# Exponential and SwiGLU product kept in PSUM, squares made by ScalarE and summed by VectorE

## What was changed

Five edits. The exponential of the scores goes back into its own PSUM bank, and the division reads it there and writes SBUF. The SwiGLU product is written over the up projection in PSUM, and both of its splits read it there. The keys' squares (128x512) and the queries' squares (128x256) are made by ScalarE in SBUF, and VectorE adds them up in one reduction per tile, in place of four (two) operations that square and sum. ScalarE squares a tile only when VectorE has summed the one before. Waits follow: banks are free after the division, or after the low split, instead of after the exponential or the product.

```diff
+        def k_square(act, q, t):
+            at = kv_at(("K", q, t))
+            act.wait_ge(kv_free[KV_BANK[at]], kv_done(at))
+            if q or t:
+                act.wait_ge(k_sum, SC * q + t)
+            nc.scalar.activation(SQ[:, :], K32[:, t, :], ACT.Square).then_inc(k_pow, 1)
+
         def kv_vector(dve, task):
...
-                dve.wait_ge(kv_free[KV_BANK[n]], kv_done(n))
+                dve.wait_ge(k_pow, SC * q + t + 1)
                 if q:
                     dve.wait_ge(k_rms, SC * (q - 1) + t + 1)
-                if q or t:
-                    dve.wait_ge(k_sum, SC * q + t)
-                for h in range(4):
-                    k = K32[:, t, h * HD:(h + 1) * HD]
-                    last = nc.vector.scalar_tensor_tensor(SQ[:, h * HD:(h + 1) * HD], k, 1.0, k, ALU.mult, ALU.mult,
-                                                          accum_out=SSK[:, t, h:h + 1])
-                last.then_inc(k_sum, 1)
+                nc.vector.tensor_reduce(SSK[:, t, :], SQ.rearrange("p (h d) -> p h d", h=4), AX_X, ALU.add).then_inc(k_sum, 1)
...
+                k_square(act, 0, 0)
+                k_square(act, 0, 1)
                 for t in range(T):
                     ln_hi_part(act, 1, t)
+                k_square(act, 0, 2)
                 kv_scalar(act, HEAD_FILL[4][0])
                 tile_after(act, ("K", 0))
                 for task in HEAD_FILL[4][1:]:
                     kv_scalar(act, task)
+                k_square(act, 0, 3)
...
-                    nc.scalar.activation(QH[:, 0, :], H32, ACT.Copy).then_inc(h_hi, 1)
+                    nc.scalar.activation(QH[:, 0, :], PS[:, UP_BANK[g % 2], :], ACT.Copy).then_inc(h_hi, 1)
...
                         kv_scalar(act, block_)
+                        if kind == "K":
+                            k_square(act, *block_[1:])
...
                 def copy_queries(p, t):
                     act.wait_ge(q_mm, T * p + t + 1)
                     if p:
-                        act.wait_ge(q_sq, T * (p - 1) + t + 1)
+                        act.wait_ge(qt_mm, p)
...
+                def square_queries(p, t):
+                    act.wait_ge(q_cp, T * p + t + 1)
+                    if p or t:
+                        act.wait_ge(q_sq, T * p + t)
+                    pair = slice(t * 2 * HD, (t + 1) * 2 * HD)
+                    nc.scalar.activation(SQ_Q[:, :], Q32[:, pair], ACT.Square).then_inc(q_pow, 1)
...
                 def exps(h, t):
-                    if h and t == 0:
-                        act.wait_ge(c_t_mm, 2 * h)
                     act.wait_ge(c_nb, T * h + t + 1)
-                    nc.scalar.activation(P32[:, t, :], PS[:, S_BANK + t, :], ACT.Exp, bias=NB[:, t:t + 1],
+                    nc.scalar.activation(PS[:, S_BANK + t, :], PS[:, S_BANK + t, :], ACT.Exp, bias=NB[:, t:t + 1],
...
# each copy_queries(p, t) is now followed by square_queries(p, t), as here between the two exponentials:
                     if 0 < h < H - QUERY_LEAD and h % 2 == 0:
                         copy_queries((h + QUERY_LEAD) // 2, 1)
+                        square_queries((h + QUERY_LEAD) // 2, 1)
...
                 def hidden_lo(g):
                     dve.wait_ge(h_hi, g + 1)
-                    nc.vector.tensor_tensor(QH[:, 1, :], H32, f32(QH[:, 0, :]), ALU.subtract).then_inc(h_lo, 1)
+                    nc.vector.tensor_tensor(QH[:, 1, :], PS[:, UP_BANK[g % 2], :], f32(QH[:, 0, :]), ALU.subtract).then_inc(h_lo, 1)
...
-                        if g:
-                            dve.wait_ge(h_lo, g)
-                        nc.vector.tensor_tensor(H32, SIL, PS[:, UP_BANK[g % 2], :], ALU.mult).then_inc(h32, 1)
+                        up = PS[:, UP_BANK[g % 2], :]
+                        nc.vector.tensor_tensor(up, SIL, up, ALU.mult).then_inc(h32, 1)
...
                 def query_sums(p, t):
                     n = T * p + t
-                    dve.wait_ge(q_cp, n + 1)
+                    dve.wait_ge(q_pow, n + 1)
                     if p and t == 0:
                         dve.wait_ge(rq, p)
-                    if n:
-                        dve.wait_ge(q_sq, n)
-                    for j in range(2):
-                        q = Q32[:, (2 * t + j) * HD:(2 * t + j + 1) * HD]
-                        last = nc.vector.scalar_tensor_tensor(SQ_Q[:, j * HD:(j + 1) * HD], q, 1.0, q, ALU.mult, ALU.mult,
-                                                              accum_out=VQ[:, j * T + t:j * T + t + 1])
-                    last.then_inc(q_sq, 1)
+                    nc.vector.tensor_reduce(VQ.rearrange("p (j t) -> p t j", j=2)[:, t, :],
+                                            SQ_Q.rearrange("p (j d) -> p j d", j=2), AX_X, ALU.add).then_inc(q_sq, 1)
...
-                        nc.vector.tensor_scalar(P32[:, t, :], P32[:, t, :], RSUM[:, t:t + 1], None, ALU.mult).then_inc(c_nrm, 1)
+                        if h and t == 0:
+                            dve.wait_ge(c_t_mm, 2 * h)
+                        nc.vector.tensor_scalar(P32[:, t, :], PS[:, S_BANK + t, :], RSUM[:, t:t + 1], None, ALU.mult).then_inc(c_nrm, 1)
...
                     if g >= 2:
-                        pe.wait_ge(silu if kind == "g" else h32, g - 1)
+                        pe.wait_ge(silu if kind == "g" else h_lo, g - 1)
...
                         if h:
-                            pe.wait_ge(c_exp, T * (h - 1) + t + 1)
+                            pe.wait_ge(c_nrm, T * (h - 1) + t + 1)
```

More of the change, by code:

```diff
@@ L218, in build @@
         kv_free = {bank: sem(f"kv_free{bank}") for bank in (0, 2, 3, 6, 7)}
-        k_sum, k_eps, k_rms, k_norm, v_hi, kt_hi = (sem(n) for n in ("k_sum", "k_eps", "k_rms", "k_norm", "v_hi", "kt_hi"))
+        k_cp, k_pow, k_sum, k_eps, k_rms, k_norm, v_hi, kt_hi = (sem(n) for n in ("k_cp", "k_pow", "k_sum", "k_eps", "k_rms", "k_norm", "v_hi", "kt_hi"))
         a_qk_mm, a_qk_hi, a_qk_lo, a_e_mm, a_max, a_exp, a_rsum, a_nrm, a_t_mm, a_t_hi, a_t_lo, a_o_mm, a_acc = (
@@ L224, in build @@
             sem("b_" + n) for n in ("g_mm", "u_mm", "silu", "h32", "h_hi", "h_lo", "d_mm", "acc"))
-        q_mm, q_cp, q_sq, qt_mm, q_hi, q_lo, vq, rq, s_mm, c_max, c_nb, c_exp, c_rsum, c_nrm, c_t_mm, c_t_hi, c_t_lo = (
-            sem("c_" + n) for n in ("q_mm", "q_cp", "q_sq", "qt_mm", "q_hi", "q_lo", "vq", "rq", "s_mm", "max", "nb", "exp", "rsum", "nrm",
+        q_mm, q_cp, q_pow, q_sq, qt_mm, q_hi, q_lo, vq, rq, s_mm, c_max, c_nb, c_exp, c_rsum, c_nrm, c_t_mm, c_t_hi, c_t_lo = (
+            sem("c_" + n) for n in ("q_mm", "q_cp", "q_pow", "q_sq", "qt_mm", "q_hi", "q_lo", "vq", "rq", "s_mm", "max", "nb", "exp", "rsum", "nrm",
                                     "t_mm", "t_hi", "t_lo"))
@@ L412, in build @@
         WAl = KT[:, 14848:15360].rearrange("p (c n) -> p c n", c=CC)
-        SIL, H32 = WORK[:, 0:512], WORK[:, 512:1024]
+        SIL = WORK[:, 0:512]
         Hh, Hl = (QH[:, k, :].rearrange("p (i n) -> p i n", i=IC) for k in range(2))
@@ L639, in _ @@
                     copy_queries(0, t)
+                    square_queries(0, t)
                     kv_scalar(act, GAP_FILL[4 + t])
@@ L650, in _ @@
                 copy_queries(1, 0)
+                square_queries(1, 0)
                 tile_after(act, ("V", 3))
@@ L663, in _ @@
                         copy_queries(1, 1)
+                        square_queries(1, 1)
                     if h + 1 < H:
@@ L671, in _ @@
                         copy_queries((h + QUERY_LEAD) // 2, 0)
+                        square_queries((h + QUERY_LEAD) // 2, 0)
                     for tile in SECOND_RELEASES.get(h, []):
```

## The computation

```
x += tanh(gx[0]) * cross_attention_0(layernorm(x), ctx)
x += tanh(gf[0]) * swiglu(layernorm(x))            # h = silu(gate) * up, 2048 wide, then w_down
x += tanh(gx[1]) * cross_attention_1(layernorm(x), ctx)
x += tanh(gf[1]) * experts(layernorm(x))           # top 2 of 8 experts and a shared one

# cross_attention_1, 16 heads of 128
q = rmsnorm(hidden @ Wq, gq);  k = rmsnorm(ctx @ Wk, gk);  v = ctx @ Wv
out = softmax(q @ k.T / sqrt(128)) @ v @ Wo

# rmsnorm
x * rsqrt(mean(x * x) + eps) * g
```

## The kernel as it stood

| what | before |
|---|---|
| median of 3 runs | 344.11 us (343.26 to 345.23) |
| the profiled execution's own time | 343.71 us |
| span of its slowest core | 342.0 us (cores 337.1 to 342.0) |
| TensorE busy | 320.0 us, 94% |
| VectorE busy | 256.7 us, 75% |
| ScalarE busy | 199.1 us, 58% |
| GpSimd busy | 155.0 us, 45% |
| mean granted TensorE clock, by core | 0.985 to 0.995 |

### One profiled run, no edit

How to read it: one execution, slowest core, us unless ns; L and a number is a source line. 1 busy time by engine, 2 the same in 40 slices (tenths; PEclk the granted TensorE clock), 3 DMA queues, 4 the chain that set the end, 5 groups by cost and what they waited for, 6 DMA issues and landing times.

```text
span 342.0 us, 5581 instructions; the slowest of 8 cores (337.1 to 342.0 us)
## 1 busy us (share of the span) xinstructions
PE 320.0 (94%) x2007; PEld 282.7 (83%) x2007; DVE 256.7 (75%) x565; ACT 199.1 (58%) x337; POOL 155.0 (45%) x128
## 2 busy tenths in 40 slices
PE   7399999998998999989999999998997979999996
PEld 6288799888887889777799898897996879898984
DVE  2589775866776678897888999999988455965653
ACT  2285664844644745757657576685656528866640
POOL 1125773289089388484433372553215342353500
PEclk9899999999999999999999999999999899999999
DMA  7522414536616435431320311303102214485501
GB/s 170 202 90 47 140 63 140 173 120 184 177 70 184 149 102 161 149 123 63 125 63 0 125 61 63 124 14 111 61 2 76 91 57 140 134 242 160 214 2 61
DMA packets 11261, 37.89 MB, mean 111 GB/s; under 512 B 1497, under 2 KB 1753, under 8 KB 11234
## 3 DMA queue, kind: packets, MB, share of 16 engines
q1 hardware_dynamic: 11234, 37.54, 35.4%
HBM read 37.01 MB, written 0.52 MB: 110 GB/s over the span
## 4 chain that ended last, share of the span: by engine, by line
PE 63%; DVE 16%; POOL 8%; ACT 4%; DMA 4%; issue 4%; SPq 1%; ACTq 0%
PE PS L132 19%; PE PS L133 18%; PE PS L134 18%; PE PS L1115 3%; POOL RK L400 3%; DVE SQ L381 3%; DMA RAW<-wkv 3%; POOL WORK L403 2%; DVE XN L868 2%; DVE NMAX L853 2%; DVE SQ_Q L842 2%; PE PS L346 1%; ACT W_hi L272 1%; DMA RAW<-wb 1%; DVE CTX_OR_PROBS L873 1%
## 5 line engine op out<-in xcount | busy, mean ns | idle before, releaser
L277 POOL TENSOR_TENSOR W_lo<-RAW,W_hi 128x1024 fp32r<-128x1024 f32 x38 | 94.3, 2486 | 80.3 <-ACT W_hi L272 80.3
L272 ACT ACTIVATE W_hi<-RAW 128x1024 fp32r<-128x1024 f32 x68 | 71.3, 1054 | 23.7 <-PE PS L134 10.2
L132 PE MATMUL PS<-XTh,W_hi 128*128 128x256 f32 x208 | 59.3, 285 | 0.1
L133 PE MATMUL PS<-XTl,W_hi 128*128 128x256 f32 x208 | 58.8, 283 | 0.0
L134 PE MATMUL PS<-XTh,W_lo 128*128 128x256 f32 x208 | 58.8, 283 | 0.0
L277 DVE TENSOR_TENSOR W_lo<-RAW,W_hi 128x1024 fp32r<-128x1024 f32 x30 | 41.2, 1378 | 14.2 <-ACT W_hi L272 14.0
L132 PEld LDWEIGHTS PS<-XTh,W_hi 128*128 128x128 f32 x208 | 39.7, 191 | 0.9 <-POOL W_lo L277 0.3
L133 PEld LDWEIGHTS PS<-XTl,W_hi 128*128 128x128 f32 x208 | 39.8, 191 | 0.6
L134 PEld LDWEIGHTS PS<-XTh,W_lo 128*128 128x128 f32 x208 | 39.7, 191 | 0.0
L624 ACT ACTIVATE XN<-PS,NB,RQ 128x512 f32<-128x512 f32 x32 | 24.9, 778 | 15.6 <-DVE NB L859 15.6
L132 PE MATMUL PS<-W_hi,CTX_OR_PROBS 128*128 128x512 f32 x64 | 26.5, 414 | 5.6 <-DVE W_lo L277 5.6
(11 more groups left out here) (161 smaller groups left out, 804.5 us busy)
## 6 DMA issues: line engine op xcount, KB each, us to landing
RAW<-wb SPq DMA_DIRECT2D x24, 512.0 KB, 4.1
RAW<-wd SPq DMA_DIRECT2D x20, 512.0 KB, 3.9
RAW<-wc SPq DMA_DIRECT2D x16, 512.0 KB, 3.3
RAW<-wkv SPq DMA_DIRECT2D x8, 512.0 KB, 5.9
RAW<-ctx_t SPq DMA_DIRECT2D x2, 256.0 KB, 3.9
X<-x SPq DMA_DIRECT2D x1, 512.0 KB, 7.3
RAW<-wa SPq DMA_DIRECT2D x1, 256.0 KB, 2.8
out<-X SPq DMA_DIRECT2D x1, 256.0 KB, 2.1
```

The source lines that it names most:

```text
L132: nc.tensor.matmul(out, a_hi, b_hi, start=first, stop=False)
L133: nc.tensor.matmul(out, a_hi, b_lo, start=False, stop=False)
L272: nc.scalar.activation(W_hi[:, i % RING, :], RAW[:, slot, :], ACT.Copy).then_inc(w_hi, 1)
L277: ops.tensor_tensor(W_lo[:, i % RING, :], RAW[:, raw_of(i)[0], :], f32(W_hi[:, i % RING, :]), ALU.subtract).then_inc(w_lo[LO_ON_VECTOR[i]], 1)
```

## Expected

TensorE was taken to bound the kernel; of 7.6 us of waits, 2.5 (division), 1.2 (query copy) and 1.5 (keys) sum to 5.2 us, less 1.5 given back, net 3.7: 340.4 us, between 336.0 and 345.0.

## On the chip

The edit saved 1.7% of the run time.

The changed kernel takes 337.88 us (median of 4 runs, 337.04 to 338.41) against 343.69 us for the kernel before (342.74 to 345.23): ratio 0.9833, 95% interval 0.9804 to 0.9863, or 5.8 us less. Forecast were 340.4 us with a range of 336.0 to 345.0.

A forecast was written before the change was run, and what follows sets the result against it.

The forecast's parts named there:

- TensorE bounds the kernel, so only its waits can be won: Whole kernel: TensorE busy 320.0 of 342.0 us; waits within the change's reach are 7.6 us in all.
- The division gives 2.5 us: TensorE's waits for the division, 3.2 us: nearly the 2.1 us of the longest and half of the rest come back.
- The division from PSUM takes 0.68 us: VectorE's division reading PSUM: not stretched, about 0.68 us each time, as 32 maxima from PSUM average 679 ns.
- The query copy gives 1.2 us: TensorE's 1.6 us wait for the query copy: 1.2 us back, as the copy waits for transposes instead of sums.
- The keys give 1.5 us: TensorE's 2.8 us wait for scaled keys: only 1.5 us back, since GpSimd's own order also delays them.
- the slow case: Key tiles: ScalarE's squares wait for VectorE's previous sum, 0.4 us each on 16 tiles, 6.4 us; 346.8 us; slower chance 0.15.
- Given back 1.5 us: Heads: ScalarE's squares between exponentials and longer PSUM divisions cost 0.1 us per head, 1.5 us in all.

## Looking back

### Why the prediction was right, and which terms were off

The forecast was 3.7 us less, 340.4 us; measured were 5.8 us less, 337.88 us. The main cause is the one that it named. VectorE's squares and divisions from SBUF to SBUF were held up until a 2.4 us operation of GpSimd ended, and TensorE waited for some of them. The changed kernel has these operations in forms that are not held. For the heads of the second attention and what follows them, an experiment shows it: when only GpSimd's low parts during the heads were cut from 1024 to 128 columns, and nothing of VectorE's was changed, the kernel before took 337.0 us, 6.0 us less, the last head's wait for its division was gone and the clock no longer fell behind it. For SwiGLU, 3.7 of the 5.8 us, the cause is argued from the traces and not shown by itself: on core 0 the change gains 1.1 and 1.4 us at the transposes behind two key tiles of which one square was stretched to 2.5 us, and 0.8 us before a product of the hidden part; with the keys' squares put back alone, 0.9 and 1.1 us came back at the same two places. In the held tile the four squares took 4.0 us, in the next one, not held, 0.9, and one sum takes 0.69; so nearly all that such a tile lost was holding. No run ended the holding there with VectorE's work unchanged. The new forms are not held: 32 divisions from PSUM take 750 to 753 ns, where 9 of 32 had been stretched, up to 2374 ns; the query sums take 407 to 419 ns, where squares had taken up to 2484.

The Trainium skill, page "SBUF — State Buffer", section "Who interferes with whom", says that VectorE and GpSimd share one pair of SBUF ports as an exclusive lock, which VectorE needs for two SBUF inputs and in its two-port modes, and not in a tensor_reduce. By that rule, the traces agree: two-input squares (up to 2484 ns) and one-input SBUF divisions (up to 2374 ns) were stretched, the sums from SBUF (up to 419 and 689 ns) and the divisions from PSUM (up to 753 ns) were not.

Term by term:

- "TensorE bounds the kernel, so only its waits can be won": held for the waits, but left out the clock. After the 2.1 us wait for the last division the granted clock fell on 6 of 8 cores (0.72 and 0.85 in two stretches of 4 us on one of them), and the way to the next layer norm took 10.75 us instead of 9.24. This 1.5 us was a term that the forecast did not have. With division and exponential put back alone, the wait came back and the clock fell on 4 of 8 cores. In the six kernels without that wait it fell at that place on none of 48 cores. The fall here does not come without the wait, but the wait does not always bring it. The Trainium skill, page "TensorE: Matmul & The Clock Gate", section "HAM oscillation — how this bites in real kernels", tells of idle gaps that send TensorE back to its lower clock; the trace agrees in direction.
- "The division gives 2.5 us": the last head's wait gave 1.6 us. But with the division put back alone the loop over heads was 1.2 us shorter, 97.5 against 98.7 us, where a division from SBUF takes 486 ns when nothing holds it, and not 751, and the bank of the scores is free before it. Apart from the clock, this part is worth 0.6 us, 0.2 of it at the first head.
- "The division from PSUM takes 0.68 us": it took 0.75. The sums were forecast at 0.68 and 0.35 and took 0.69 and 0.41; halving the size does not halve the time. The forecast took the sums' size, and that they are not held, from maxima that read PSUM; the sums read SBUF, and that they are not held either came true without a reason in it.
- "The query copy gives 1.2 us", as it waits for the transposes instead of the sums: with the queries' squares put back alone the loop took 1.8 us more, 100.5 against 98.7 (the whole kernel 0.7 us more), most of it in one turn that held a 2.48 us square. The mechanism was right, the size a little low.
- "The keys give 1.5 us": in the SwiGLU stage they gave 2.3 on top of the rest, and with only the product's part taken out, 3.5 of that stage's 3.7 us were left. Against it stands 1.3 us in the head, where no square of before was stretched and ScalarE's extra squares made TensorE wait 1.7 us for V. The forecast had the danger (ScalarE waits for the last sum, ahead of other work), but priced it only as the slow case; it came true once, in the head.
- The SwiGLU product had no term, and no reason was given for that. It is worth 1.2 us where the keys' part is missing and 0.2 us beside it.
- "Given back 1.5 us", for ScalarE's squares between the exponentials and for the longer divisions, was rather low. Exponential and division in PSUM alone cost 1.2 us in the loop, and the changed loop takes 98.7 us where the old code, with GpSimd's operations cut short, took 96.2; so up to 2.5 us are given back there, and the loop as a whole gains only 0.2 us over before (98.9).

By stages the 5.8 us are: SwiGLU 3.7, last head 1.6, clock behind it 1.5, loop 0.2, less 1.3 in the head and with 0.1 of rounding. The forecast had 1.5 for SwiGLU and nothing for the clock and the head. That it missed by no more than 2.1 us is in part luck: 3.7 us that it lacked in SwiGLU and the clock stood against 1.3 us that it lacked in the head, and 0.4 us that it had too much in the loop and the last head (2.2 forecast, 1.8 measured).

A lighter VectorE is not needed for what the heads and the stretch behind them gain: with GpSimd's parts cut, VectorE's operations stayed, and the kernel's time fell as far. For SwiGLU, whose time stayed at 104.7 us in that run, a part of the gain can be the lighter work; by the sizes above it is the small one. And the amount of VectorE's work does count. With every sum of the changed kernel made three times it took 349.5 us, 11.6 us more, some 2 us of it by a clock that fell in the head. Open is how much of the cut run's 6.0 us comes from GpSimd being free sooner; no run separates that.

### What to carry to other kernels

Where VectorE and GpSimd both work on SBUF, look at each line's median and longest duration, not at its mean: a median of 284 ns with a longest of 2484 shows an operation that is held. See whether the long ones start inside an operation of GpSimd and end with it. The price is read at the turn where TensorE waits, not from the sum of the stretches. Moving an operand to PSUM or turning the operation into a sum ended the holding here. PSUM has a price in each instance (0.27 us per division here), so it pays most where the held operation ends a chain. Moving work to an idler engine can add a handshake to its in-order queue: check the stage in which nothing was held, since there it can only cost.

### What the runs showed of the hardware that was not expected

- With a single wait of 2.1 us for TensorE the granted clock fell on 10 of 16 cores (two kernels with that wait), during it or within 1.5 us of its end, which cost 1.4 to 2.8 us more than the wait itself; on the other 6 the clock stayed at 1.00. A wait of 1.7 us for V, on 32 cores of four kernels, brought no fall; one of 4.1 us at the same place brought it on 8 of 8.
- ScalarE's exponential takes 747 ns into PSUM and took 778 ns into SBUF, both from PSUM with 128x512 elements.
- A reduction from SBUF was not held by GpSimd although both worked on SBUF: 24 key sums and 8 query sums started inside one of its low parts, over 8 cores, and none took more than 689 and 421 ns.
- The product's low split took 1299 ns on average from SBUF and 688 from PSUM, a larger fall than the division's rise, yet worth only 0.2 us beside the keys' part.
